# Context attention on one core: heads and maxima moved by transfers, batches interleaved over one another, mask and maximum in one vector call

## The chip, the cores and the metric

The kernel runs on one core of a Trainium2 chip. The metric is the device time of one execution in microseconds; lower is better. Engines are named as in the profile: PE is TensorE (matmul), PEld its weight loads, DVE is VectorE, ACT is ScalarE, POOL is GpSimd, SP is SyncE, whose queue issues the transfers here.

## The reference

Eight batches of 256 tokens of 128 features pass through four levels, each an attention and a feed-forward part. Four of the attentions have 16 heads of 8 features over 256 queries and 256 keys; three take keys and values from a context, one is causal over its own tokens. They are what the change touches.

```python
# level 1: keys and values are the context, a mask per batch
scores = jnp.einsum('bqhd,bkhd->bhqk', q, k)
scores = jnp.where(mask == 0, jnp.float32(-1e+20), scores)
attn = jax.nn.softmax(scores / jnp.float32(E ** 0.5), axis=3)
out = jnp.einsum('bhqk,bkhd->bqhd', attn, v).reshape(b, l, e)
out = out @ W_out.T + b_out
# level 2: the same with projected q, k, v of each head and a mask over keys alone
# level 3: projected q, k, v, logits + mask * -1000000000.0, one mask for all batches
# level 3, feed-forward part: causal attention with rotary tables over its own tokens
```

## The kernel before

The program is a list of stages with a barrier after each (`run_stage`). Inside a stage every engine has its own instruction list, and the order of work is written out by hand with semaphores. The activations lie transposed in SBUF: `C.XT`, 128 features by 2048 tokens. There is no planner.

The attentions of 16 heads share one function, `attend` (L788). It is called four times, here called L1, L2, L3x and L3f in the order of the program. L1 has a mask per batch, L2 a key mask that is one more row of K (`A.key_mask`), L3x a mask in float32 that is taken in three bfloat16 parts (three masks), L3f the causal mask. Before each call `split_parts` (L749) writes Q and K as three bfloat16 parts each to DRAM (`qk_parts`).

In `attend` a batch is worked in eight slices of two heads. SP stacks the products of the parts as rows: `QS` and `KS` hold 48 rows per head (49 with the key mask), one head at partitions 0 to 63 and one at 64 to 127, in two buffers. A batch takes 48 transfers of 16 KB, in two halves of four slices (52 with the key mask). For every pair of heads TensorE runs a first pass with the queries on the partitions (`pass_a`, L886), adds the mask by a product with an identity (L891), and DVE takes the row maxima (`maximum`, L994). Once a batch's 16 maxima are there, DVE splits their negative into three bfloat16 parts (`split_max`), TensorE turns them (L934) and ACT copies them (`NMT`, L1056). The second pass has the keys on the partitions (`pass_b`, L906), adds the turned mask (L909) and, with a selecting matrix `sel`, the negative maxima (L913). ACT takes the exponential of two heads at a time (L1062). `values` (L928) multiplies it with the values `VB`, each head with a column of ones so that the sum comes along; two heads stand in two groups of 32 columns. POOL copies the values into `VB` (L860).

Four heads at a time fill a bank, ACT copies it (`keep_out`, L1069), and 16 matmuls with 0/1 matrices (`place_out`, L944) bring the heads and their sums to their features. DVE inverts the sums (L1010) and multiplies (L1014), TensorE projects (L950), DVE adds the result to `XT` (L1019).

The first pass of batch n+1 runs beside the second pass of batch n. Batches 2 to 5 are hardware loops over two batches on every engine. Before the first load SP waits for four fills of `QS` and `KS` with ones (L985 to L988). The vector call that the new version uses for the maximum, `tensor_tensor_reduce`, is in the kernel already, in the feed-forward part of level 2 (L1815); there, too, transfers from SBUF to SBUF bring `VP` from `VV` (L1607).

Of the kernel before, what the change touches and what calls it, by code (L numbers as in the profile page):

```python
# [14 lines left out]
P = 128  # L15
# [772 lines left out]
def attend(nc, C, A):  # L788

    KR = ROWS + (1 if A.key_mask is not None else 0)

    LOADS = 4 * sum(n for _, n, _, _ in STACK) + (2 if A.key_mask is not None else 0)
    VW = 32
    HG = NG // 2

    def body(stacked00, stacked01, stacked10, stacked11, consts_in, ones_set, v_staged, a_ready, a_max, nm_ready, nm_turned, nm_kept, b_ready, p_ready, pv_done,
             o_kept, o_placed, o_normed, inverted, y_ready, added, own):
        stacked = ((stacked00, stacked01), (stacked10, stacked11))
        with ExitStack() as s:
            sb = sbuf(nc, s)
            QS, KS = sb("QS", [P, 2, NG, S], BF16), sb("KS", [P, 2, NG, S], BF16)
            sel = sb("selm", [P, NH, P], BF16)
            place = sb("place", [P, 4, 2, P])
            VB = sb("VB", [P, 2, 2, NH, VW])
            mx = sb("mx", [P, 2, NH])  # L810
            nm = sb("nm", [P, 2, 2, 4, NH], BF16)
            nr = sb("nr", [P, 2, NH])
            NMT = sb("NMT", [P, 2, S], BF16)
            PT = sb("PT", [P, 2, 2, 2, S])
            OH = sb("o_heads", [P, 2, 2, S])
            rec = sb("rec", [P, S])
            oT = sb("oT", [P, S])
# [3 lines left out]

            bankO, bankT = C.ps[6], C.ps[7]
            NMP = bankA[0][:, 0:S // 2].bitcast(BF16)

            @block.sync
            def _(sp):
                for r in (0, 64):
                    sp.dma_start(sel[r:r + 48, :, :], C.c["max_rows"]).then_inc(consts_in, 16)
                sp.dma_start(place[:, :, :, :], C.c["head_places"]).then_inc(consts_in, 16)
                sp.wait_ge(ones_set, 1)  # L830

                def load(t, p, half):
                    done = stacked[p][half]
                    G = slice(half * HG, half * HG + HG)
                    for s0, n, qp, kp in STACK:
                        for hh in range(2):

                            rows = slice(64 * hh + HD * s0, 64 * hh + HD * (s0 + n))
# [4 lines left out]
                    if A.key_mask is not None:  # L843
                        for hh in range(2):
                            sp.dma_start(KS[64 * hh + ROWS:64 * hh + ROWS + 1, p, G, :], A.key_mask(t)).then_inc(done, 16)
# [1618 lines left out]
```

## Time and profile before

| | |
|---|---|
| median of 3 runs | 4729.24 us (4727.98 to 4732.92) |
| the profiled execution, its own time | 4726.6 us |
| its span in the profile | 4724.8 us |
| busy | PE 3782.6 (80%), DVE 2910.2 (62%), ACT 2276.9 (48%), POOL 1339.6 (28%) |
| mean granted TensorE clock | 0.876 of full speed |
| the four calls of `attend`, first second pass to end | 478.7 to 696.2, 956.1 to 1151.8, 3798.9 to 4116.5, 4262.3 to 4480.6 us |

A row of a stretch begins with its start and end and its length in us, then gives for PE, PEld, DVE, ACT and POOL the busy time and the number of instructions, then the granted TensorE clock as a part of full speed, the busy share of the 16 DMA engines and what they moved in GB/s. A row of a timeline has the start and the busy time in us, the engine, the line, the operation with what it writes and reads, the number of instructions merged into it, and in brackets the idle time before it and what ended it. SPq is the SP queue at the issue of a transfer. Matmuls overlap one another, so the price of a group is the distance to the start of the next.

### The profile page before, as it was taken

Reading aid. Unit: us, or ns where it says so; the run is one execution under the profiler, and the core shown is the slowest. Engines: PE = TensorE matmul, PEld = TensorE weight load, DVE = VectorE, ACT = ScalarE, POOL = GpSimd, SP = SyncE. Lnnn points to the kernel's source line nnn. Section 1 sums busy time; section 2 is a strip of 40 time slices with the busy share of each in tenths; the row PEclk is TensorE's granted clock in tenths of the full one; section 3 lists DMA queues with packets and bytes.
Section 4 is the critical chain, followed back from the end, with each engine's and each line's share of the span. In section 5 each row is a group of like instructions: output and inputs, shape, how many; then the busy total and the mean of one; then the engine's idle time right before and its main releaser. Section 6 shows DMA issues by size and latency. Waiting matters only on the chain. (4 is left out here: it accounts for less than half of the span.)

```text
span 4724.8 us, 71694 instructions
## 1 busy us (share of the span) xinstructions
PE 3782.6 (80%) x22866; PEld 2297.9 (49%) x22866; DVE 2910.2 (62%) x7820; ACT 2276.9 (48%) x5144; POOL 1339.6 (28%) x913
## 2 busy tenths in 40 slices
PE   4952992377899699789969988996998499939978
PEld 3730330133577377557737755773775134313445
DVE  4456448654787588678758867875886433364433
ACT  1011331133687488568738866884886222223321
POOL 0000000000564366256526634652663000000000
PEclk6555996688899899999989999998999799969989
DMA  0001100110000000000000000000000100011000
GB/s 19 0 5 63 30 15 5 43 35 24 21 5 5 26 5 5 21 8 5 5 25 5 4 22 8 5 5 25 4 5 3 46 22 20 7 50 30 17 27 9
DMA packets 134485, 80.46 MB, mean 17 GB/s; under 512 B 57834, under 2 KB 125304, under 8 KB 134140
## 3 DMA queue, kind: packets, MB, share of 16 engines
q1 hardware_dynamic: 134140, 76.22, 5.6%
q8 instruction: 173, 2.83, 0.3%
q14 instruction: 172, 1.41, 0.1%
HBM read 56.12 MB, written 13.64 MB: 15 GB/s over the span
## 5 line engine op out<-in xcount | busy, mean ns | idle before, releaser
L1642 PE MATMUL psum<-Wqkv,xs 128*128 128x512 f32 x1152 | 634.5, 639 | 97.2 <-DVE xs L1757 64.9
L994 DVE TENSOR_REDUCE mx<-psum 128x2 f32<-128x512 f32 x512 | 332.9, 688 | 520.4 <-PE psum L891 427.0
L1865 POOL TENSOR_TENSOR t<-qk,TB 128x512 f32<-128x512 f32 x384 | 568.2, 1501 | 58.1 <-ACT sqk L1892 58.1
L1815 DVE CUSTOM_DVE_ANT_0 sml<-psum,win,nrq 128x160 f32<-128x160 f32 (+1 forms) x1536 | 471.6, 363 | 179.9 <-PE psum L1666 177.4
L1944 ACT ACTIVATE el<-sml,nml 128x160 f32<-128x160 f32 (+1 forms) x1536 | 510.0, 408 | 51.3 <-DVE nml L1815 49.6
L1062 ACT ACTIVATE PT<-psum 128x1024 f32<-128x1024 f32 x256 | 261.6, 1024 | 491.4 <-PE psum L913 491.3
L1870 POOL TENSOR_TENSOR t<-t,t 128x1024 f32<-128x1024 f32 x192 | 458.2, 2386 | 16.2 <-DVE t L1767 1.2
L1688 PEld LDWEIGHTS psum<-VV,pO 128*128 128x128 f32 x3072 | 379.2, 192 | 57.2 <-issue 37.3
L1688 PE MATMUL psum<-VV,pO 128*128 128x65 f32 x3072 | 389.1, 270 | 6.6 <-ACT pO L1959 6.1
L1873 POOL TENSOR_TENSOR t<-t,rt 128x512 f32<-128x512 f32 x192 | 205.7, 1072 | 659.7 <-DVE rt L1780 659.2
L145 POOL TENSOR_TENSOR xc<-xc,y 128x512 f32<-128x512 f32 x64 | 92.6, 1467 | 934.3 <-ACT y L159 934.3
L860 POOL COPY VB<-VA 128x144 f32 (+1 forms) x64 | 18.2, 321 | 1058.3 <-PE psum L928 817.8
L1666 PE MATMUL psum<-kTl,qTl 64*128 64x160 f32 (+1 forms) x3072 | 293.8, 310 | 0.0
L1666 PEld LDWEIGHTS psum<-kTl,qTl 64*128 64x128 f32 x3072 | 210.7, 186 | 138.0 <-issue 128.0
L1891 ACT ACTIVATE qk<-psum 128x512 f32<-128x512 f32 x384 | 228.9, 596 | 97.5 <-PE psum L1642 97.4
L1642 PEld LDWEIGHTS psum<-Wqkv,xs 128*128 128x128 f32 x1152 | 183.9, 199 | 167.3 <-DVE xs L1757 69.9
L1767 DVE TENSOR_TENSOR t<-qk,TA 128x1024 f32<-128x1024 f32 x192 | 262.7, 1368 | 0.0
L928 PE MATMUL psum<-PT,VB 128*32 128x256 f32 x2048 | 261.3, 393 | 1.3 <-ACT PT L1062 0.7
L886 PE MATMUL psum<-KS,QS 48*128 48x256 bf16 (+1 forms) x1024 | 107.8, 292 | 189.4 <-DMA KS<-qk_parts 93.9
L1674 PE MATMUL psum<-ident,el 128*128 128x128 f32 x1536 | 240.3, 280 | 22.5 <-ACT el L1944 13.6
L1959 ACT ACTIVATE pO<-psum 128x512 f32<-128x512 f32 x384 | 229.4, 597 | 58.4 <-PE psum L1674 58.3
L1764 DVE TENSOR_REDUCE n<-sqk 128x16 f32<-128x1024 f32 x192 | 233.2, 1215 | 34.7 <-ACT sqk L1892 34.7
(473 smaller groups left out, 7121.4 us busy)
## 6 DMA issues: line engine op xcount, KB each, us to landing
qk_parts<-parts SPq DMA_DIRECT2D x24, 512.0 KB, 2.6
QS<-qk_parts SPq DMA_DIRECT2D x768, 16.0 KB
KS<-qk_parts SPq DMA_DIRECT2D x768, 16.0 KB
Wqkv<-in_L_ffn_Wqkv_dram SPq DMA_DIRECT2D x18, 512.0 KB, 4.5
VP<-VV SPq DMA_DIRECT2D x192, 32.5 KB, 1.9
Wo<-in_L_ffn_Wo_dram SPq DMA_DIRECT2D x6, 512.0 KB, 6.3
mi<-in_mask_Bx1xSxS_ik_dram SPq DMA_DIRECT2D x1, 2048.0 KB
place<-in_head_places_dram SPq DMA_DIRECT2D x4, 512.0 KB, 4.4
```

Of the source, the lines that this page charges most:

```text
L928: mm = nc.tensor.matmul(out, VB[:, p, kt, h, :], PT[:, sl % 2, x, kt, :], start=(kt == 0), stop=(kt == 1), skip_group_check=True)
L994: nc.vector.tensor_reduce(mx[:, :, h], bankA[h % 2][:, :].rearrange("p (t k) -> p t k", t=2), AX.X, ALU.max).then_inc(a_max, 1)
L1062: nc.scalar.activation(PT[:, sl % 2, :, :, :].rearrange("p x t s -> p x (t s)"), bankB[sl % 2], ACT.Exp, scale=A.scale).then_inc(p_ready, 1)
L1642: nc.tensor.matmul(F[:, :], xs[:, u // 2 % 2, u % 2 * P:(u % 2 + 1) * P], Wqkv[:, w:w + CH], start=True, stop=True).then_inc(p_full, 1)
L1666: mm = nc.tensor.matmul(SC[c % 2][:, hh, x * W:(x + 1) * W], qT[r, p, 2 * c + x, :], kT[r, p, 2 * c + x, k0:KW], start=(x == 0), stop=True ...
L1674: mm = nc.tensor.transpose(SC[c % 2][:, 0, k * P:(k + 1) * P], e[:, c % 2, k, WIN:KW], C.ident[:, :])
L1688: mm = nc.tensor.matmul(bankO[:, k * (LD + 1):(k + 1) * (LD + 1)], pO[:, c % 2, k, :], VV[:, u % 3, 4 * c + k, :], start=(k == 0), stop=(u ...
L1767: nc.vector.tensor_tensor(t1[:, u % 2, :, H, :], qk[:, :, H, :], TA[:, u % 2, :, :].unsqueeze(2).to_broadcast([P, 2, HH, LD]), ALU.mult).t ...
L1815: last = nc.vector.tensor_tensor_reduce(sm[:, c % 2, k, 0:W], SC[c % 2][:, hh, x * W:(x + 1) * W], win[:, u % 2, 0, KW - W:KW], nrq8[:, u ...
L1865: nc.gpsimd.tensor_tensor(t2[:, :, H, d * H2:(d + 1) * H2], qk[:, :, H, (1 - d) * H2:(2 - d) * H2], TB[:, u % 2, :, d * H2:(d + 1) * H2].u ...
L1870: nc.gpsimd.tensor_tensor(t, t, t2[:, :, H, :], ALU.add).then_inc(t2_ready, 1)
L1944: last = nc.scalar.activation(e[:, c % 2, k, KW - W:KW], sm[:, c % 2, k, 0:W], ACT.Exp, scale=-1.0, bias=nm[:, c % 2, k:k + 1])
```

## The change

`attend` is written anew, and its four callers prepare for it:

- The stacking of Q and K uses four buffers and loads a whole batch at once: 24 transfers (26 with the key mask), of 32 KB each.
- Maxima: the split into parts is done by POOL. After turning and copying, six transfers write the parts into three more rows of `QS`, which meet rows of ones in `KS`; the selecting matmuls go.
- The mask of the first pass is no longer added by TensorE. DVE adds mask and takes the maximum in one call per 256 keys (`tensor_tensor_reduce`), two calls per head. Without a mask (L2) it stays one reduction per head.
- `values` takes four heads at a time in four groups of 32 columns, straight from `VA`, which has eight columns of ones per head. POOL's copies go.
- The heads and their sums go to their features by 32 transfers per batch from SBUF to SBUF (`oraw`, `osum`); the placing matmuls go.
- In L3f the parts of the causal mask that hide everything are not computed, and ACT's exponential covers 768 of 1024 columns.
- All batches are written out, without hardware loops, in a new order: the last first passes of batch n+1 and the first of n+2 run beside the second pass of n, head by head.

The core of the diff:

```diff
-    VW = 32
-    HG = NG // 2
+    KB = KR + 3
+    NP = 4
+    SPAN = P + S if A.causal else 2 * S
...
+                def load(n):
+                    p = n % NP
+                    parts = lambda w: C.qk_parts[w, :, :, n * S:(n + 1) * S].rearrange("k (g x d) t -> x k d g t", x=2, d=HD)
+                    sp.wait_ge(ones_set, SETS * (p + 1))
+                    sp.wait_ge(half_set, SETS * (p + 1))
+                    if n >= NP:
+                        sp.wait_ge(b_ready, 8 * (n - NP) + 8)
+                    for s0, count, qp, kp in STACK:
+                        for x in range(2):
+                            for k in range(count):
+                                rows = slice(64 * x + HD * (s0 + k), 64 * x + HD * (s0 + k + 1))
+                                sp.dma_start(QS[rows, p, :, :], parts(0)[x][qp]).then_inc(stacked[p], 16)
+                                sp.dma_start(KS[rows, p, :, :], parts(1)[x][kp + k]).then_inc(stacked[p], 16)
...
+                def place_max(n):
+                    sp.wait_ge(nm_kept, n + 1)
+                    for x in range(2):
+                        for k in range(3):
+                            row = 64 * x + KR + k
+                            sp.dma_start(QS[row:row + 1, n % NP, :, :], NMT[(3 * x + k) * NG:(3 * x + k + 1) * NG, n % 2, :]).then_inc(m_placed, 16)
+
+                def place_out(n, half):
+                    sp.wait_ge(o_kept, 2 * n + half + 1)
+                    if n >= 2:
+                        sp.wait_ge(o_normed, n - 1)
+                    for g in range(2):
+                        for j in range(4):
+                            h = 8 * half + 4 * g + j
+                            sp.dma_start(oraw[HD * h:HD * (h + 1), n % 2, :], OH[32 * j:32 * j + HD, half, g, :]).then_inc(o_placed[half], 16)
+                            sp.dma_start(osum[HD * h:HD * (h + 1), n % 2, :], OH[32 * j + HD:32 * j + 2 * HD, half, g, :]).then_inc(o_placed[half], 16)
+
+                load(0)
+                load(1)
+                load(2)
+                place_max(0)
+                for n in range(B):
+                    if n >= 1:
+                        place_out(n - 1, 1)
+                    if n + 3 < B:
+                        load(n + 3)
+                    place_out(n, 0)
+                    if n + 1 < B:
+                        place_max(n + 1)
+                place_out(B - 1, 1)
...
+                def pass_b(n, sl):
+                    p = n % NP
+                    if sl == 0:
+                        pe.wait_ge(m_placed, 96 * (n + 1))
+                    if 8 * n + sl >= 2:
+                        pe.wait_ge(p_ready, 8 * n + sl - 1)
...
+                            out = bankO[32 * j:32 * j + 32, q % 2 * S + q0:q % 2 * S + S]
+                            mm = nc.tensor.matmul(out, A.VA[:, 2 * n + kt, 2 * HD * h:2 * HD * h + 32], PT[:, (2 * q + j // 2) % 4, j % 2, kt * S:(kt + 1) * S - q0], start=(kt == 0), stop=(kt == 1), skip_group_check=True)
...
+                for n in BATCHES:
+                    values(n - 1, 2)
+                    pass_a(n + 1, 5)
+                    pass_a(n + 1, 6)
+                    values(n - 1, 3)
+                    pass_a(n + 1, 7)
+                    pass_b(n, 0)
+                    pass_a(n + 1, 8)
+                    project(n - 2)
+                    pass_a(n + 1, 9)
+                    pass_b(n, 1)
+                    pass_a(n + 1, 10)
+                    pass_b(n, 2)
+                    pass_a(n + 1, 11)
+                    pass_b(n, 3)
+                    pass_a(n + 1, 12)
+                    pass_a(n + 1, 13)
+                    values(n, 0)
+                    pass_a(n + 1, 14)
+                    pass_b(n, 4)
+                    pass_a(n + 1, 15)
+                    pass_b(n, 5)
+                    pass_a(n + 2, 0)
+                    values(n, 1)
+                    pass_a(n + 2, 1)
+                    pass_b(n, 6)
+                    pass_a(n + 2, 2)
+                    pass_b(n, 7)
+                    pass_a(n + 2, 3)
+                    turn_max(n + 1)
+                    pass_a(n + 2, 4)
...
+                    if A.seen is None:
+                        last = nc.vector.tensor_reduce(mx[:, n % 2, :, x, g], bankA[x].rearrange("p (t k) -> p t k", t=2), AX.X, ALU.max)
+                    else:
+                        for t in range(2):
+                            keys = P if A.causal and t == 0 else S
+                            last = nc.vector.tensor_tensor_reduce(seen[:, x, t, 0:keys], bankA[x][:, t * S:t * S + keys], A.seen(n)[:, t, 0:keys], 1.0, -3e38, ALU.add, ALU.max, accum_out=mx[:, n % 2, t, x, g:g + 1])
...
+                for n in BATCHES:
+                    residual(n - 2)
+                    for i in range(12, 16):
+                        maximum(n + 1, i)
+                    normalise(n - 1)
+                    for i in range(0, 12):
+                        maximum(n + 2, i)
...
+                for n in range(B):
+                    pool.wait_ge(a_max, 16 * n + 16)
+                    if n >= 1:
+                        pool.wait_ge(nm_turned, n)
+                    m = mx[:, n % 2, :, :, :]
+                    st.then(nc.gpsimd.tensor_scalar(neg[:, :, :, :], m, -1.0, None, ALU.mult))
+                    st.then(nc.gpsimd.tensor_copy(nm[:, :, :, 0, :], neg[:, :, :, :]))
...
+                for n in BATCHES:
+                    keep_max(n + 1)
+                    weights(n, 7)
+                    weights(n + 1, 0)
+                    weights(n + 1, 1)
+                    keep_out(n, 1)
+                    weights(n + 1, 2)
+                    weights(n + 1, 3)
+                    weights(n + 1, 4)
+                    weights(n + 1, 5)
+                    keep_out(n + 1, 0)
+                    weights(n + 1, 6)
```

Steps of batches that don't exist are left out of these lists. `normalise` waits for both halves of `place_out`, takes one reciprocal of 256 columns from `osum` and multiplies `oraw` with it. DVE fills the ones of rows 96 to 127 buffer by buffer, POOL those of rows 32 to 63. The callers fill `VA` with eight columns of ones per head instead of one.

## Rows read from the trace of the kernel before

**Rows 1.** Stretches: the four calls, from the first second pass to the end.
```profile
478.70:696.20 217.50, 214.91 (x1646) 89.27 (x1646) 99.76 (x185) 77.79 (x88) 3.46 (x12) 0.99 0.08 23
956.10:1151.80 195.70, 165.56 (x1406) 84.57 (x1406) 98.83 (x186) 77.09 (x87) 3.45 (x12) 0.90 0.10 28
3798.90:4116.50 317.60, 315.11 (x2126) 135.70 (x2122) 102.89 (x185) 77.75 (x87) 3.45 (x12) 0.99 0.06 16
4262.30:4480.60 218.30, 215.79 (x1646) 89.40 (x1646) 99.76 (x185) 77.75 (x87) 3.56 (x12) 0.98 0.08 23
```

**Rows 2.** Stretches: one steady batch of L1 and one of L3x.
```profile
533.10:560.40 27.30, 27.30 (x213) 11.42 (x213) 13.91 (x26) 9.78 (x12) 0.57 (x2) 1.00 0.11 30
3880.30:3920.80 40.50, 40.50 (x277) 17.54 (x277) 14.36 (x26) 9.76 (x11) 0.58 (x2) 1.00 0.07 20
```

**Rows 3.** Timeline of PE, one slice of two heads in L1.
```profile
565.22 0.39 PE L886 MATMUL psum<-KS,QS 48*128 48x256 bf16 x4
565.54 0.60 PE L891 MATMUL psum<-MQ,identb 128*128 x2
566.08 1.06 PE L928 MATMUL psum<-PT,VB 128*32 128x256 f32 x8
567.07 0.39 PE L906 MATMUL psum<-QS,KS 48*128 48x256 bf16 x4
567.39 0.60 PE L909 MATMUL psum<-MK,identb 128*128 x2
567.93 0.39 PE L913 MATMUL psum<-NMT,selm 48*128 48x256 bf16 x4
```

**Rows 4.** Timeline of the SP queue, L2, the batches written out.
```profile
932.93 0.30 SPq L841 DMA_DIRECT2D QS<-qk_parts  x1
933.27 0.30 SPq L842 DMA_DIRECT2D KS<-qk_parts  x1
933.62 1.41 SPq L845 DMA_DIRECT2D KS<-key_bias  x2
```

**Rows 5.** SP queue, SBUF to SBUF in level 2's feed-forward part, and its landing.
```profile
1258.51 2.52 SPq L1607 DMA_DIRECT2D VP<-VV  x4
...
DMA to landing us min/median/max: 1.9/1.9/3.0
```

**Rows 6.** Timeline of the SP queue, a load into 8 partitions.
```profile
877.97 0.28 SPq L1209 DMA_DIRECT2D w<-in_L_xattn_Wv_dram  x1
```

**Rows 7.** Timeline of DVE, two of four calls in level 2's feed-forward part.
```profile
1340.50 0.35 DVE L1815 CUSTOM_DVE_ANT_0 sml<-psum,win,nrq 128x128 f32<-128x128 f32 x1
1340.78 0.08 DVE L1815 DVE_READ_ACCUMULATOR2_ANT nml<- 128x1 f32 x1
1340.78 0.35 DVE L1815 CUSTOM_DVE_ANT_0 sml<-psum,win,nrq 128x128 f32<-128x128 f32 x1
```

**Rows 8.** Timeline of the end of L1.
```profile
687.38 1.02 ACT L1062 ACTIVATE PT<-psum 128x1024 f32<-128x1024 f32 x1 [1.15 <-PE psum L913]
...
689.45 3.72 PE L944 MATMUL psum<-o_heads,place 128*128 128x256 f32 x16
689.56 0.60 ACT L1069 ACTIVATE o_heads<-psum 128x512 f32<-128x512 f32 x1 [1.16 <-PE psum L928]
693.21 1.77 DVE L1010 RECIPROCAL rec<-psum 128x128 f32<-128x128 f32 x2 [9.69 <-PE psum L944]
695.01 0.42 DVE L1014 TENSOR_TENSOR oT<-psum,rec 128x256 f32<-128x256 f32 x1
...
696.23 0.48 DVE L1019 SCALAR_TENSOR_TENSOR XT<-psum,bo_t,XT 128x256 f32<-128x256 f32 x1 [0.79 <-PE psum L950]
```

**Rows 9.** The first pass of batch 0 alone in L1: its stretch, one mask.
```profile
456.00:480.00 24.00, 14.22 (x56) 2.56 (x56) 11.43 (x22) 0.38 (x1) 0.00 (x0) 0.50 0.17 48
...
459.30 1.04 PE L891 MATMUL psum<-MQ,identb 128*128 128x512 bf16 x2
```

**Rows 10.** Timeline of the start of L1: a fill with ones, the first load.
```profile
438.06 1.76 DVE L985 MEMSET QS<- 32x2048 f32 x1 [1.08 <-PEq L57]
...
446.54 0.29 SPq L841 DMA_DIRECT2D QS<-qk_parts  x1
```

More of the change, by code:

```diff
@@ L1071, in batch @@
-                def batch(n, p, after):
-                    for sl in range(8):
-                        weights(n, sl)
-                        if sl == 4:
-                            keep_out(n, 0)
-                    keep_out(n, 1)
-                    if after is not None:
-                        keep_max(after, 1 - p)
-                keep_max(0, 0)
-                batch(0, 0, 1)
-                batch(1, 1, 2)
-                with act.Fori(1, B // 2 - 1) as i:
-                    batch(i * 2, 0, i * 2 + 1)
-                    batch(i * 2 + 1, 1, i * 2 + 2)
@@ L1086, in _ @@
-                batch(B - 2, 0, B - 1)
-                batch(B - 1, 1, None)
-    run_stage(nc, ["stacked00", "stacked01", "stacked10", "stacked11", "consts_in", "ones_set", "v_staged", "a_ready", "a_max", "nm_ready", "nm_turned", "nm_kept", "b_ready", "p_ready",
-                   "pv_done", "o_kept", "o_placed", "o_normed", "inverted", "y_ready", "added", "own"], body)
+                    if not known(n):
+                        return
+                    i = 8 * n + sl
+                    act.wait_ge(b_ready, i + 1)
@@ L1259, in l2_xattn @@
         A.scale = float(E) ** -0.5
-        A.key_mask = lambda t: C.key_bias[bass.ds(t, 1), :].unsqueeze(1).to_broadcast([1, NG // 2, S])
-        A.masks = None
+        A.key_mask = lambda t: C.key_bias[t:t + 1, :].unsqueeze(1).to_broadcast([1, NG, S])
+        A.causal, A.seen, A.masks = False, None, None
         attend(nc, C, A)
@@ L1325, in l3_xattn @@
         A.key_mask = None
-        A.masks = [(lambda b, k=k: A.MQ[:, k, :, :].rearrange("p t s -> p (t s)"), lambda b, k=k: A.MK[:, k, :, :].rearrange("p t s -> p (t s)")) for k in range(3)]
+        A.causal = False
+        A.seen = lambda b: A.MF[:, :, :]
+        A.masks = [lambda b, k=k: A.MK[:, k, :, :].rearrange("p t s -> p (t s)") for k in range(3)]
         attend(nc, C, A)
@@ L2357, in l3_ffn @@
             A.key_mask = None
-            flat = lambda m: m[:, :, :].rearrange("p t s -> p (t s)")
-            A.masks = [(lambda b: flat(A.MQ), lambda b: flat(A.MK))]
+            A.causal, A.masks = True, None
+            A.seen = lambda b: A.MQ[:, :, :]
             attend(nc, C, A)
@@ L2382, in causal_masks @@
     rows = lambda m: np.ascontiguousarray(m.reshape(2, P, S).transpose(1, 0, 2))
-    return rows(hidden), rows(hidden.T)
+    return rows(hidden)
 def program(nc, ins, consts, out, stages):
@@ L2411 @@
 STAGES = [l0_xattn, l0_ffn, l1_xattn, l1_ffn, l2_xattn, l2_ffn, l3_xattn, l3_ffn]
-def head_places():
-    out = np.zeros((P, 4, 2, P), np.float32)
-    for h in range(NH):
-        row, feature = 32 * (h % 4), HD * h
-        out[row:row + HD, h // 4, 0, feature:feature + HD] = np.eye(HD)
-        out[row + HD, h // 4, 1, feature:feature + HD] = 1.0
-    return out
 def constants():
```

395 lines of the change are left out of this document (166 added, 229 removed).

## The prediction, made before the changed kernel ran

> **What bounds the kernel now.** I read the page first for the shares of the engines (TensorE leads), then cut the span into the four calls of `attend`, since the change touches little else. Counted from the first second pass to the end they take 217.5, 195.7, 317.6 and 218.3 us [rows 1], 949 of 4724.8. In the first, third and fourth TensorE is busy 99% of the time at full clock; DVE is at about 46% or less, ACT at 36%. The steady batch shows it bare: 27.3 us with 27.3 us of TensorE, 40.5 with 40.5 where there are three masks [rows 2]. So work taken off TensorE is worth its full time there, until something else ends last. The second call is at 85% and clock 0.90: it already waits in part for transfers, since its SP queue issues 52 per batch. Then I looked for the next bound: the timeline of TensorE gives the price of each piece [rows 3], that of SP the price of one issue [rows 4 to 6], those of DVE and ACT the rest [rows 7, 8].
>
> **What leaves TensorE.** One pair of heads takes 2.93 us: first pass 0.31, its mask 0.54, values 0.99, second pass 0.32, its mask 0.54, added maxima 0.23 [rows 3]. The mask of the first pass and the added maxima go: 0.77 x 8 = 6.2 us per batch. The 16 placing matmuls, 3.72 us in a row [rows 8], go. Values of four heads stand side by side in four column groups. Two now stand so and cost 0.99; four cost 0.99 if all run at once and 1.98 if only two do. I take 0.99 (4.0 us per batch, 4 calls), since what is asked of the array is only a wider form of what it does. The Trainium skill (TensorEngine Tiling, Tiling Modes) lists 128x32 as four independent tiles; by it the 4.0 stands, without it 7.9. TensorE then has per batch 16 x 0.3 (first pass, now head by head) + 8 x 0.86 + 4.0 + 0.9 (transposes, projection) = 16.6 us with one mask. Two more masks cost (40.5 - 27.3) / 16 = 0.83 per pass [rows 2], so three make 16.6 + 8 x 0.83 = 23.2; the calls without a full mask have about 13.
>
> **What the vector call costs DVE.** `tensor_tensor_reduce` appears in the trace with 128 columns from PSUM: starts lie 0.27 us apart, its accumulator read included [rows 7]. For 256 columns I add 128 at the same slope, about 0.40; the bounds are 0.27 and 0.54. Two per head, 16 heads: 12.8 us, plus reciprocal 1.77, product 0.42, residual 0.48 [rows 8]: 15.5 us. ACT keeps 8 x 1.02 + 2 x 0.60 + 0.4 = 9.8. The maxima's split moves to POOL: six calls on 32 elements; the nearest it shows are copies of 144 elements at 0.57 us for two [rows 2], so 6 x 0.29 = 1.7, bounds 0.6 and 6, hidden under SP's list below. None of these is the longest.
>
> **What SP now has to issue.** Per batch: 24 stacking transfers (26 with key mask) instead of 48 (52), 6 that write the maxima into rows of QS, and 32 that place the heads: 62. Unrolled, one QS/KS issue follows the last after 0.344 us over a burst (0.35 between the last of one and the next start in [rows 4]). For the new ones, SBUF to SBUF, 8 partitions, one piece each, there is no equal row. By shape the nearest is 0.28-0.30 us busy for 8 rows [rows 6], the same as QS. By route the nearest is VP from VV, 0.63 each [rows 5], but it has 32 partitions with 4 pieces of 260 bytes. I take 0.344 and keep 0.63 as the other end. The maxima go to one partition, as key_bias does (0.70, [rows 4]): between 0.34 and 0.63 I take 0.5. A transfer lands 1.9 us after its issue starts [rows 5], 1.6 after it ends.
>
> **The loop that closes.** SP's order for batch n is place_out(n-1,1), load(n+3), place_out(n,0), place_max(n+1). The second pass of n+1 waits for place_max(n+1). ACT keeps the second half of n only after two exponentials of n+1, and SP's next place_out(n,1) waits for that; the next load is queued behind it. So every batch pays the whole SP list and then, with SP idle: landing 1.6, two second passes with what lies between them, two exponentials, the copy 0.60. SP's list is 32 x 0.344 + 24 x 0.344 + 6 x 0.5 = 22.3 us (L2: 23.6). TensorE stands idle for some 10 us before each of these starts. Where it worked in bursts between waits (59% busy) the granted clock was 0.50, that is 1.2 GHz, and a mask pair took 1.04 [rows 9], against 0.60 at full clock [rows 3]; a pass of 0.32 becomes 0.6. I therefore price the gap cold: 1.64 + 0.6 + 0.7 + 0.6 + 1.64 on TensorE, then 1.1 + 0.6: with landing 8.4 us; warm it is 6.1. The Trainium skill (TensorE: Matmul & The Clock Gate, Part 1) says an idle array falls back to half rate until it has been busy again; by it 8.4, against it 6.1. Without a mask 6.4, causal 6.2 (its exponential has 768 of 1024 columns), three masks 8.5 (little idle, so nearly warm).
> Full iteration T (n = 1 to 4): L1 30.7, L2 30.0, L3x 30.8, L3f 28.5. Iterations 0, 5, 6 have no load or no first placing: L1 22.4, L2 20.4, L3f 20.2; in L3x TensorE's 23.2 and the chain to the sixth exponential end later than SP, 27. The last batch, from its first second pass: second half kept, 16 more transfers behind 16 others, landing, reciprocal, product, projection, residual: 26.5, 25, 29, 25.
> Sums, 3 short + 4 full + last: L1 216.5 (before 217.5, so -1), L2 206 (195.7: +10.5), L3x 233 (317.6: -84.4), L3f 199.6 (218.3: -18.7). Together -93.6.
>
> **Starts.** Before, SP issues the first load only after four fills of 1.76 us, at 446.54 [rows 10], and the second pass begins at 478.7. After, one quarter of such a fill is enough: first load at 439.2, 8.3 us of issues, landing 1.6, first pass of 16 x 0.80 + 0.6 on DVE's pace, POOL 1.7 and turn 1.1, place_max 3.0 + 1.6: 470, so -8.7. In L2 the queued loads of batches 1 and 2 hold place_max back (78 issues): -4; L3x -10.7, L3f -10. Wider fills of VA cost about +1.5 in three stages. Sum -29.
> Total: -93.6 - 29 = -123. The profiled execution takes 4726.6 (span 4724.8 and 1.8 around it): 4604. The median is 2.6 higher: 4606.
>
> **The rivals.** *SBUF to SBUF issues cost 0.63.* For it: VP and key_bias, two unlike shapes that both cost about 0.6 [rows 4, 5]. Against: every other transfer of 8 rows [rows 6]. Then each of seven iterations grows by 32 x 0.29 + 0.8 = 10 us, in four stages 280, less 13 hidden in L3x, plus 14 x 4 in the last batches and 3 at the starts: +326, 4932. It decides from 0.344 + 0.29 x 123/326 = 0.45 us per issue upwards: above that the kernel is slower. The Trainium skill (Trainium Kernel Development and Optimization, Key Constraints) says issuing from several engines saves the sequencer's issue time only; here that time is the bound, and only SP issues. *A load of 64 pieces issues slower than one of 32.* The same 0.63 on 24: 7 x 4 x 4 = +112: about 4718, no change. Against: 8 rows of one piece and 8 of four cost alike. *Gaps stay warm and the maxima issue at 0.34:* -64, 4543. *SP is not the bound*, because the list overlaps the gap more than I read: iterations of 20 as in the short ones, -9 x 16: 4460. *Only two column groups run at once:* shows in L3x alone, +12.
>
> **Chances.** The forecast with its warm and cold ends, 4540 to 4690: 0.60. Issues at 0.63: 0.22. Something between the two prices, 4700 to 4870: 0.06. Slow loads: 0.05. SP not the bound: 0.07. Faster by over 0.2% (9.5 us, about what a measurement of this kernel tells from no change) 0.70, within 0.04, slower 0.26. The likeliest case's own range is 4540 to 4690; to leave out no more than two in ten the whole must reach the slow issue: 4540 to 4935.
>
> **What would show it.** SP busy for most of each `attend`, TensorE at 50 to 60% there, with its longest wait on the DMA of QS; SP's spacing in the head placings (0.34 or 0.63 settles the main rival); a batch of about 30 us in L1, L2 and L3x while loads last and 20 to 27 at the end; clock below 1 in L1; DVE's pair of calls at 0.80. The prediction is wrong if the placings cost other than 0.34, or if TensorE waits for DVE and not for the transfers.

## The result, and the profile after

The changed kernel takes 5001.99 us (median of 4 runs, 4996.51 to 5014.33), the kernel before beside it 4730.32 (4727.98 to 4732.92): a ratio of 1.058, 95% interval 1.056 to 1.060. It is slower by 272 us, where 4606 us, faster by 123, had been forecast with a range of 4540 to 4935. The profiled execution took 4996.5 us for a span of 4994.7.

The page's busy shares come first, then the two groups that the new attention passes belong to. The idle time and what ended most of it stand behind the last bar.

```profile
PE 3512.1 (70%) x20777; PEld 2150.7 (43%) x20818; DVE 2884.8 (58%) x8748; ACT 2253.1 (45%) x5144; POOL 1386.1 (28%) x1061
...
L915 PE MATMUL psum<-QS,KS 51*128 51x256 bf16 (+2 forms) x1024 | 175.5, 349 | 373.1 <-DMA QS<-NMT 371.7
L886 PE MATMUL psum<-KS,QS 48*128 48x256 bf16 (+2 forms) x1024 | 231.7, 358 | 264.9 <-DVE mx L1004 90.2
```

TensorE is rid of 270 us of work (it had been busy for 80% of the span) and now stands still for 373 us ahead of the second passes. What ends that wait is the transfer of the maxima into QS. The four calls and one full batch of each, in the columns of [rows 1, 2]:

```profile
479.80:786.70 306.90, 165.57 (x1118) 54.44 (x1134) 99.30 (x440) 75.90 (x87) 9.92 (x42) 0.64 0.14 20
1051.70:1347.80 296.10, 129.85 (x1006) 51.43 (x1006) 88.50 (x128) 72.75 (x87) 9.92 (x42) 0.57 0.15 21
3992.00:4316.90 324.90, 201.04 (x1367) 77.21 (x1390) 98.26 (x440) 76.17 (x87) 9.93 (x42) 0.77 0.14 19
4455.30:4750.50 295.20, 142.00 (x1262) 68.21 (x1262) 85.45 (x440) 61.85 (x87) 9.91 (x42) 0.57 0.12 21
...
549.40:591.70 42.30, 22.45 (x147) 7.34 (x148) 14.65 (x67) 9.50 (x12) 1.42 (x6) 0.62 0.20 27
1119.10:1160.40 41.30, 18.90 (x134) 7.18 (x132) 12.99 (x19) 9.21 (x12) 1.42 (x6) 0.50 0.22 27
4071.40:4116.80 45.40, 29.30 (x178) 10.60 (x180) 14.48 (x67) 9.56 (x12) 1.42 (x6) 0.73 0.20 24
4523.60:4564.40 40.80, 20.31 (x165) 9.47 (x165) 12.53 (x67) 7.83 (x11) 1.42 (x6) 0.54 0.17 27
```

The calls take 1223.1 us together against 949.1 in [rows 1]: +274. All the rest of the execution takes 3773.4 against 3777.5. So the whole loss lies inside the four calls. A full batch is 40 to 45 us long, in every call, whatever TensorE (19 to 29 us) and DVE (12.5 to 14.7) have to do in it. That sameness says that something common to the four sets the pace. It is SP's list, the transfers that SP issues in one batch. This is the batch of 549.4 to 591.7 in L1 on the SP queue; the 24 loads are shortened to their first and last, the heads' 32 placings to six:

```profile
554.51 0.64 SPq L855 DMA_DIRECT2D o_raw<-o_heads  x1
555.20 0.64 SPq L856 DMA_DIRECT2D o_sum<-o_heads  x1
...
564.55 0.62 SPq L856 DMA_DIRECT2D o_sum<-o_heads  x1
565.29 0.40 SPq L835 DMA_DIRECT2D QS<-qk_parts  x1
...
573.40 0.32 SPq L836 DMA_DIRECT2D KS<-qk_parts  x1
573.82 0.64 SPq L855 DMA_DIRECT2D o_raw<-o_heads  x1
...
583.19 0.62 SPq L855 DMA_DIRECT2D o_raw<-o_heads  x1
583.86 0.62 SPq L856 DMA_DIRECT2D o_sum<-o_heads  x1
584.53 4.36 SPq L846 DMA_DIRECT2D QS<-NMT  x6
```

From 554.51 to 588.89 SP never pauses. A placing of a head follows the last after 0.667 us (583.86 less 583.19), where the forecast had 0.344; a maximum takes 0.68 (median start to start) where it had 0.5; a load 0.35, as forecast. 32 x 0.667 + 24 x 0.35 + 6 x 0.68 is 33.8 us, and then SP waits 7.95 us for the copy of the second half: 41.8, of 42.3 measured. What the wait (the gap, below) is made of stands on ACT and PE. The first three rows are the beginning of that batch, the last is its end, which is the beginning of the next one's gap:

```profile
549.36 1.02 ACT L1074 ACTIVATE PT<-psum 128x1024 f32<-128x1024 f32 x1 [17.71 <-PE psum L923]
552.98 1.02 ACT L1074 ACTIVATE PT<-psum 128x1024 f32<-128x1024 f32 x1 [2.60 <-PE psum L923]
553.90 0.59 ACT L1082 ACTIVATE o_heads<-psum 128x512 f32<-128x512 f32 x1
...
590.08 0.61 PE L915 MATMUL psum<-QS,KS 51*128 51x256 bf16 x4 [13.41 <-DMA QS<-NMT]
```

The maxima land 1.2 us after SP's last issue has ended (588.89 to 590.08); second pass, exponential, second pass, exponential and the copy follow, and only then may SP place the next half. TensorE stands idle for 13.4 us there, and for 11.3 to 13.0 us ahead of the other second passes of L1 up to 633 us.

### The profile page after: what moved, and what is told of

Same layout as the page of the kernel before. It is cut to its first block and busy times, and to the rows that moved or that the text cites. A ratio compares the mean times of both kernels' runs of the same rounds, so it can differ in the third digit from the quotient of the medians.

```text
span 4994.7 us, 66990 instructions
## 1 busy us (share of the span) xinstructions
PE 3512.1 (70%) x20777; PEld 2150.7 (43%) x20818; DVE 2884.8 (58%) x8748; ACT 2253.1 (45%) x5144; POOL 1386.1 (28%) x1061
## 5 line engine op out<-in xcount | busy, mean ns | idle before, releaser
L1074 ACT ACTIVATE PT<-psum 128x1024 f32<-128x1024 f32 (+1 forms) x256 | 245.3, 969 | 683.4 <-PE psum L923 361.2
L915 PE MATMUL psum<-QS,KS 51*128 51x256 bf16 (+2 forms) x1024 | 175.5, 349 | 373.1 <-DMA QS<-NMT 371.7
L886 PE MATMUL psum<-KS,QS 48*128 48x256 bf16 (+2 forms) x1024 | 231.7, 358 | 264.9 <-DVE mx L1004 90.2
L886 PEld LDWEIGHTS psum<-KS,QS 48*128 48x128 bf16 (+1 forms) x1024 | 60.7, 106 | 457.8 <-DVE mx L1004 180.2
L915 PEld LDWEIGHTS psum<-QS,KS 51*128 51x128 bf16 (+1 forms) x1024 | 74.3, 114 | 414.5 <-DMA QS<-NMT 382.8
```

The source lines that it names most:

```text
L886: mm = nc.tensor.matmul(bankA[x][:, t * S:t * S + keys], QS[r, n % NP, g, t * P:(t + 1) * P], KS[r, n % NP, g, 0:keys], start=True, stop=T ...
L915: mm = nc.tensor.matmul(bank[:, x, kt * S:(kt + 1) * S - q0], KS[r, p, sl, kt * P:(kt + 1) * P], QS[r, p, sl, q0:S], start=(kt == 0), stop ...
L1074: nc.scalar.activation(PT[:, sl % 4, :, 0:SPAN], bankB[sl % 2][:, :, 0:SPAN], ACT.Exp, scale=A.scale).then_inc(p_ready, 1)
```

## The experiments

All times are medians with the runs' extremes in brackets, all ratios against the kernel before on the same chip in the same hours (its medians are 4730.0 to 4733.0). The name of each run stands in brackets. Batches or iterations are counted from one first second pass to the next.

**The route of the placings** (dram_source). The 32 transfers of a batch read rows of a tensor in DRAM instead of o_heads in SBUF. Rows, pieces and waits stay; the attention's values are then not those of the heads.

```
-  sp.dma_start(oraw[HD*h:HD*(h+1), n % 2, :], OH[32*j:32*j + HD, half, g, :])
+  sp.dma_start(oraw[HD*h:HD*(h+1), n % 2, :], src[HD*h:HD*(h+1), :])
```

> The 32 placing transfers of a batch read 8 rows of 1 KB from DRAM instead of from the heads in SBUF (the values that reach the projection are then not the heads'; all else, the number, shapes, waits and landings of the transfers, stays). Theory A, the route sets the price of an issue: their spacing falls from 0.667 to about 0.34 us, a full iteration in L1 from 42.3 to about 31.5, the kernel to about 4670 us. Theory B, the shape (8 partitions, one piece) or their place in the queue sets it: spacing 0.66, time 5000.

Measured: 4688.08 us (4681.68 to 4697.13), 0.992 (0.989 to 0.994). It is 314 us less than the changed kernel, from a change of where 32 equal transfers read. The SP queue:

```profile
588.52 0.29 SPq L857 DMA_DIRECT2D o_sum<-in_ctx_dram  x1
588.86 0.29 SPq L856 DMA_DIRECT2D o_raw<-in_ctx_dram  x1
589.20 0.29 SPq L857 DMA_DIRECT2D o_sum<-in_ctx_dram  x1
589.53 4.06 SPq L846 DMA_DIRECT2D QS<-NMT  x6
```

Placings now stand 0.338 apart. The four full batches of each call take 31.5, 31.2, 33.2 and 29.8 us on average, in the order of the calls, against 30.7, 30.0, 30.8 and 28.5 forecast. But for its maxima (0.68 us) this is the kernel that the prediction had described, and it is faster by 0.8%.

**The price by itself** (probe). The kernel before with one more stage ahead of it, in which SP, and then ACT, issue bursts of eight transfers of one form each.

> The kernel before with one stage more at its start, which issues bursts of eight transfers of eleven forms on the SP queue and two on the ACT queue. Theory A: SBUF to SBUF costs 0.6 to 0.67 us an issue in every shape from 8 to 128 rows, DRAM to SBUF and SBUF to DRAM 0.28 to 0.35 at 8 rows. Theory B: 8 rows of one piece cost the same from either side. Writing one partition in one piece from DRAM: 0.6 if the single partition is what made key_bias dear, 0.34 if it was its repeated source.

The kernel ran once with that stage, in 4808.78 us. Each row is one burst of eight. In order: SBUF to DRAM, DRAM to SBUF, SBUF to SBUF (8 rows of 1 KB each), SBUF to SBUF with 16 rows, DRAM to one partition in one piece, 8 rows of DRAM folded into one partition, DRAM to DRAM, and on the ACT queue DRAM to SBUF and SBUF to SBUF:

```profile
25.45 2.69 SPq L232 DMA_DIRECT2D pr_dram<-pr_src  x8
29.15 2.63 SPq L232 DMA_DIRECT2D pr_dst<-pr_dram  x8
32.91 5.54 SPq L232 DMA_DIRECT2D pr_dst<-pr_src  x8
39.62 4.97 SPq L232 DMA_DIRECT2D pr_dst<-pr_src  x8
...
65.12 2.27 SPq L232 DMA_DIRECT2D pr_dst<-pr_dram  x8
...
73.01 5.14 SPq L232 DMA_DIRECT2D pr_dst<-pr_dram  x8
79.57 5.03 SPq L232 DMA_DIRECT2D pr_dram<-pr_dram  x8
85.86 2.94 ACTq L243 DMA_DIRECT2D pr_dst<-pr_dram  x8
89.94 5.38 ACTq L243 DMA_DIRECT2D pr_dst<-pr_src  x8
```

Between DRAM and SBUF an issue costs 0.34 us either way. Within SBUF, or within DRAM, it costs 0.63 to 0.67, with 8, 16, 32 or 128 rows and with 64 bytes or 1 KB each (32, 128 and 64 bytes lie in the bursts left out: 0.63, 0.64 and 0.67). Folding eight rows into one partition costs 0.64 from DRAM too, a single piece 0.29. The queue makes no difference. So in these bursts the price goes by the pair of memories and by whether the rows are folded, not by size. This also fits the two dear rows of before: VP from VV is SBUF to SBUF [rows 5]; key_bias comes from DRAM, but goes in several pieces into one partition [rows 4], and the folded burst is the nearest to it.

**Fewer placings** (one_per_head). Values and ones stand interleaved in VA, so that a head's values and sums leave in one transfer of 16 rows: 16 per batch instead of 32.

```
-  sp.dma_start(oraw[HD*h:HD*(h+1), n % 2, :], OH[32*j:32*j + HD, half, g, :])
-  sp.dma_start(osum[HD*h:HD*(h+1), n % 2, :], OH[32*j + HD:32*j + 2*HD, half, g, :])
+  sp.dma_start(oboth[HD*h:HD*(h+1), n % 2, :, :], OH[32*j:32*j + 2*HD, half, g, :])
```

> Values and ones alternate in VA, so that a head's 16 rows (value, sum) go by one transfer of 16 rows to one tile with two columns blocks: 16 placing transfers a batch instead of 32, the same bytes. Theory A, a fixed price of 0.667 us per SBUF to SBUF transfer: 10.7 us less in each of 28 iterations and as much in the last batches, about 4690 us, level with the kernel before. Theory D, the price grows with rows: a transfer of 16 rows costs 1.3 us and the time stays at 5000.

Measured: 4708.34 us (4700.50 to 4711.75), 0.995 (0.993 to 0.997). Halving the number does what halving the price did, some 20 us apart: the cost is per issue.

**Fewer maxima** (max_in_two). Three rows per transfer, two transfers instead of six.

```
-  for k in range(3): sp.dma_start(QS[row + k:row + k + 1, ...], NMT[(3*x + k)*NG:(3*x + k + 1)*NG, ...])
+  sp.dma_start(QS[row:row + 3, ...], NMT[3*x*NG:3*(x + 1)*NG, ...])
```

> The changed kernel with the six transfers of the maxima made two (3 rows each instead of 1). If every issue of such a route costs 0.67 us whatever its rows, each list is 4 x 0.67 = 2.7 us shorter; there are 8 lists in each of 4 calls, so 32 x 2.7 = 86 us less, about 4916. If the price went by rows, 6 x 0.67 would stay and the time would be 5002. If SP's list were not the bound, it would also stay.

Measured: 4939.22 us (4932.27 to 4944.34), 1.044 (1.043 to 1.046): 63 us less than the changed kernel, 86 expected. The two issues lie 0.80 us apart, not 0.67, so a list shrinks by 4.1 - 1.6 = 2.5 us, 80 in all; where the other 17 stayed was not followed. The batch of L1 shown above shrank from 42.3 to 39.9. Still the price is per issue far more than per row.

**The order of SP's list** (loads_last). The load of batch n+3 is issued after the maxima of n+1 instead of ahead of the placings, so that it falls into the gap.

```
   place_out(n - 1, 1)
-  load(n + 3)
   place_out(n, 0)
   place_max(n + 1)
+  load(n + 3)
```

> SP issues load(n+3) after place_max(n+1) instead of before place_out(n,0); nothing else changes. Theory A, the loop is SP's list from place_out(n-1,1) to place_max(n+1) plus a gap of 8.6 us in which SP idles: the 8.4 us of load issues move into the gap, full iterations in L1 fall from 42.3 to 34, as short as those without a load; 16 of them, about 134 us: 4868. Theory C, the transfers' data on the DMA engines, not the issues, sets the pace: the same bytes in another order, 5000 within 1%.

Measured: 4902.42 us (4900.96 to 4905.16), 1.036 (1.034 to 1.039): 100 us less. Full batches of L1 take 34.2 us instead of 42.3, the 8.4 us of a load less:

```profile
545.93 0.60 PE L915 MATMUL psum<-QS,KS 51*128 51x256 bf16 x4 [3.52 <-DMA QS<-NMT]
580.13 0.60 PE L915 MATMUL psum<-QS,KS 51*128 51x256 bf16 x4 [3.58 <-DMA QS<-NMT]
```

This shows the form of the loop, list plus gap: placings and maxima 25.4 us, and behind them the gap of 7.95, in which the load of 8.4 us now runs; 25.4 + 8.4 is 33.8. The gap is filled, and SP is busy throughout.

**The start** (hold_back). SP waits for the first load to land before it issues the second.

```
   load(0)
+  sp.wait_ge(stacked[0], 16 * LOADS)
   load(1)
```

> The changed kernel with one wait added: SP begins the second load only when the first has landed. In the changed kernel the first load was issued from 438.34 to some 447 us and landed only at 453.8, with 48 more transfers issued behind it. Theory A (later transfers share the engines with the first ones): it lands at about 449, the first second pass starts some 4 to 5 us earlier in each of the four calls, 15 to 20 us in all, about 4984. Theory B (a load of 64-piece transfers takes that long by itself): it lands at 454 again, the others come later, and the time is 5002 or a little more.

Measured: 5014.30 us (5009.35 to 5020.10), 1.060 (1.058 to 1.062). The first pass starts at 454.66 for a first issue at 439.2, in the changed kernel at 453.79 for 438.34:

```profile
453.79 0.61 PE L886 MATMUL psum<-KS,QS 48*128 48x256 bf16 x4 [19.18 <-DMA KS<-qk_parts]
```

```profile
454.66 0.61 PE L887 MATMUL psum<-KS,QS 48*128 48x256 bf16 x4 [19.22 <-DMA KS<-qk_parts]
```

15.5 us from first issue to landing in both. As a whole the run is 12 us slower than the changed kernel. The transfers queued behind the first load do not slow it; a load of 24 transfers of 64 pieces (768 KB) takes that long by itself, which is 51 GB/s. The 4.7 us lost at the start of L1 are the data's time, not SP's.

**All three that help, and the next bound** (short_list). One transfer per head, maxima in two, load last; the maxima of batch 0 also ahead of the third load.

> Three edits together: one transfer per head (16 instead of 32), the maxima in two, the load of the next batch last in SP's order (place_max(0) also ahead of the third load). Placing list per iteration 16 x 0.63 + 2 x 0.67 = 11.4 us, the load (8.3 us) falls into the gap of 8.6 us. If the loop is list plus gap: some 20 to 22 us; but the chain from the first second pass of a batch to its sixth exponential (15.5 us, from iterations without a load) plus 8 issues (5.0), maxima (1.4) and landing (1.6) gives 23.5 in L1 and 21 in L2 and L3f, and L3x is held by TensorE near 27. Sum against one_per_head (4708): L1 and L2 about 7 us less in 4 iterations each, L3f 8, L3x 5, and 2 to 3 less in the other three: 4708 - 108 - 30 = about 4570. If TensorE at the low clock becomes the bound: 4620.

Measured: 4549.26 us (4546.64 to 4557.36), 0.962 (0.960 to 0.964). The list besides the load is 16 x 0.63 + 2 x 0.79 = 11.7 us, and a batch of L1 or L2 takes 24 to 26 while loads last. What is waited for has changed:

```profile
PEld psum L884 <- DMA KS<-qk_parts: 17.5, 5, 4.4
PE psum L884 <- DMA KS<-qk_parts: 15.0, 5, 3.9
...
PE psum L913 <- DMA QS<-NMT: 5.8, 2, 5.3
```

Between 500 and 650 us TensorE stands five times for the late load (15.0 us in all, longest 3.9) and twice for the maxima. The waits of a first pass for the maxima of DVE (6.9 us in all) are not shown. Two versions went at the late load. In the first (max_first) the maxima are placed ahead of the first half of the heads, the load behind both, and the second load waits for the first to land:

```
   place_out(n - 1, 1)
-  place_out(n, 0)
   place_max(n + 1)
+  place_out(n, 0)
   load(n + 3)
```

> As short_list, with two changes of order: the maxima of the next batch are placed ahead of the first half of this batch's heads (so 8 issues leave the chain to the next second pass, replaced by the wait for one more exponential), and the second load waits until the first has landed. The chain is then 15.5 + 1.9 + 1.4 + 1.6 = 20.4 us in L1 instead of 23.5: 3 us in 28 iterations less what L3x cannot give, 60 us, and 15 at the starts if those transfers share: about 4500. If the order does not matter (TensorE bound at the low clock): as short_list within 10 us.

Measured: 4624.06 us (4612.73 to 4626.45), 0.977 (0.975 to 0.979), 75 worse than short_list where 50 less was expected. Batches without a load became short (15.2 and 12.2 us at the end of L1 and L2), those with one became 30, with TensorE waiting up to 11.5 us for KS<-qk_parts: the load starts 5 us later and lands some 6 us after its last issue. The run makes two changes at once, so the held-back second load has some part in the 75 us; in hold_back the same wait cost 12. The second version (four_ahead) loads one batch further ahead:

```
-  load(n + 3)
+  load(n + 4)
```

> As short_list (4549), but after the maxima of batch n+1 SP loads batch n+4 instead of n+3 (all four buffers are filled at the start). In short_list TensorE stood 3.3 to 5 us per batch before a first pass of L885 whose load had landed 6.5 us after its last issue. If that lateness is what holds those batches, it goes: about 3 us in 5 or 6 iterations of three calls and 1 in L3x, some 50 to 60 us, about 4495. If the chain from second pass to second pass (23 us with 16 issues of 0.63) is as long anyway, 4540 to 4550.

Measured: 4540.60 us (4522.35 to 4544.07), 0.959 (0.957 to 0.962). The wait for the load goes, and little with it: 9 us instead of 50. One of the waits that took over stands on DVE:

```profile
535.40 0.42 DVE L1003 CUSTOM_DVE_ANT_0 seen<-psum,MQ 128x256 f32<-128x256 f32 x1
535.75 0.08 DVE L1003 DVE_READ_ACCUMULATOR2_ANT mx<- 128x1 f32 x1
539.81 1.75 DVE L1011 RECIPROCAL rec<-o_both 128x256 f32<-128x256 f32 x1 [3.98 <-DMA o_both<-o_heads]
541.60 0.42 DVE L1015 TENSOR_TENSOR oT<-o_both,rec 128x256 f32<-128x256 f32 x1
```

The reciprocal heads DVE's queue and waits 3.98 us for the placings; the maxima of the batch after next stand behind it, and TensorE's next first pass behind those. So it was put five heads later (normalise_later):

```
-  normalise(n - 1)
-  for i in range(0, 12): maximum(n + 2, i)
+  for i in range(0, 5): maximum(n + 2, i)
+  normalise(n - 1)
+  for i in range(5, 12): maximum(n + 2, i)
```

> As four_ahead (4541), with VectorE's reciprocal and product of batch n-1 five heads later in its order. In four_ahead VectorE stood 4.0 us ahead of the reciprocal waiting for the heads' transfers, TensorE 4.6 us behind it for the maxima. If this head-of-queue wait now holds the loop, 3 to 4 us go in 6 iterations of three calls: 4470 to 4490. If the chain through placings and exponentials is as long by itself: 4541 within 10 us.

Measured: 4546.54 us (4542.25 to 4547.36), 0.961 (0.959 to 0.962): no gain. DVE waits for no transfer any more, and TensorE waits for the maxima instead (seven times between 500 and 650 us, 24.9 in all). By these rows what is left is the ring through second passes, exponentials, copy, the transfer of the maxima and back. This is argued from the waits; no run took the ring apart further.

**A second issuer** (two_issuers). As four_ahead, but ACT issues the second half's eight placings behind its own copy.

> As four_ahead, but the eight transfers of each batch's second half of heads are issued by ScalarE behind its copy, and no longer by SP. ScalarE's own work is some 9.5 us of a batch of 24, and 8 issues of 0.665 are 5.3 us more, ahead of its third exponential. If SP's issue time holds the loop, 5.2 us per iteration go and the time is 4400 to 4450. If the chain through the exponentials holds it, the 5.3 us on ScalarE come on top of it: 28 x 3 to 5 us more than four_ahead, 4600 to 4640.

Measured: 4647.76 us (4640.07 to 4649.53), 0.983 (0.981 to 0.985), 107 more than four_ahead.

```profile
565.33 0.59 ACT L1078 ACTIVATE o_heads<-psum 128x512 f32<-128x512 f32 x1
565.95 5.66 ACTq L1086 DMA_DIRECT2D o_both<-o_heads  x8
571.71 3.07 ACT L1070 ACTIVATE PT<-psum 128x1024 f32<-128x1024 f32 x3 [5.79 <-issue]
```

ACT's exponentials wait 5.8 us behind its issues, and those are in the ring. SP issues eight transfers less, and the ring pays for them. The Trainium skill (Trainium Kernel Development and Optimization, Key Constraints) says that issuing from several engines saves the sequencer's issue time alone. This run agrees so far as the second queue gained nothing else, and the row shows what its issues cost on an engine with work of its own: 5.79 us.

**The low clock** (warm_gap). The changed kernel with 56 matmuls more (overwritten later) ahead of each batch's second passes.

```
+  for k in range(56): nc.tensor.matmul(bank[:, 0, 0:S], KS[0:KR, p, 0, 0:P], QS[0:KR, p, 0, :], start=True, stop=True)
   pe.wait_ge(m_placed, 96 * (n + 1))
```

> The changed kernel, with 56 matmuls of 256 columns (their results are overwritten) issued ahead of each batch's second passes, while TensorE stands idle for 11 to 13 us waiting for the maxima's transfers. They take 6 us at full clock and 12 at half. If TensorE's low clock is part of the gap, as the prediction had it (8.4 against 6.1 us), 2.3 us per iteration go in the three calls where it is low: 21 x 2.3 = 48 us, about 4955, and the granted clock of the iterations rises. If the clock does not matter to the loop, since SP's list holds it: 5002. If the extra matmuls end after the maxima have landed: up to 3 us more per batch, 5060.

Measured: 5014.12 us (5011.15 to 5015.48), 1.060 (1.058 to 1.062). The matmuls fill the wait, but they do not keep the clock. The stretches of one batch, the last figure but two being the clock:

```profile
578.50:580.50 2.00, 2.00 (x20) 1.54 (x17) 0.78 (x4) 0.00 (x0) 0.00 (x0) 0.72 0.64 62
580.50:582.50 2.00, 2.00 (x21) 1.73 (x19) 0.00 (x0) 0.00 (x0) 0.00 (x0) 1.00 0.22 28
582.50:584.50 2.00, 2.00 (x14) 1.47 (x13) 0.00 (x0) 0.00 (x0) 0.00 (x0) 0.63 0.06 12
584.50:587.40 2.90, 2.89 (x14) 1.68 (x12) 0.00 (x0) 0.00 (x0) 0.00 (x0) 0.50 0.06 13
...
593.00:598.00 5.00, 5.00 (x20) 1.75 (x20) 2.19 (x11) 2.20 (x3) 0.00 (x0) 0.50 0.00 0
```

TensorE is busy without a break from 570.9 to 587.4, the extra matmuls running from 578.7 on. The clock was 0.50 from 570 to 578.5, rises to 1.00 and falls back to 0.50, all within that busy stretch (21 matmuls in 2 us, then 14 in 2.9). Since the clock of the second passes was not raised, the run says nothing of what a full clock would give; SP's gap stayed at 7.95 us and the batch at 42.3. The same matmuls, 32 of them, in normalise_later (later_and_warm):

> normalise_later with 32 such extra matmuls (3.4 us at full clock, 6.9 at half) ahead of each batch's second passes. If the low clock stretches the six slices between the first second pass and the sixth exponential (15.5 us where 6 x 1.6 would do at full clock), 2 to 4 us go per iteration in three calls: 40 to 80 us less than normalise_later. If not, the same or up to 60 us more, since the extra matmuls then only stand in the way of other work of TensorE.

Measured: 4569.48 us (4545.79 to 4590.78), 0.966 (0.961 to 0.970). L1 ran at 19 to 29 us a batch, L3x mostly at 30 to 32 instead of 25 to 28. It is no gain, and it leaves the clock's share open too.

**One part of the change alone.** First the kernel before with its loops written out and nothing else (before_unrolled), then that kernel with mask and maximum in one vector call, and no transfer added (vector_mask_alone).

> The kernel before with the batch loops written out, nothing else. If the loops of the engines cost nothing where TensorE is busy all the time: 4730 within 0.3%; in the second call, where transfers are waited for, at most 10 us less.

Measured: 4709.50 us (4703.67 to 4712.40), 0.996 (0.995 to 0.997). L1, L3x and L3f keep their 27.3, 40.5 and 27.3 us a batch; L2 falls from 23 to 28 to an even 20.1. Its exponentials span 153.3 us instead of 185.7, while the whole gained 20.5; the rest was lost again behind it, some 7 us between the end of L2 and L3x and 6 at the start of L3x. No run looked for the cause.

```
-  mm = nc.tensor.matmul(bankA[x][:, :], C.identb[:, :], A.masks[k][0](n), start=False, stop=(k == NM - 1))
-  nc.vector.tensor_reduce(mx[:, :, h], bankA[h % 2][...], AX.X, ALU.max)
+  for t in range(2):
+      nc.vector.tensor_tensor_reduce(seen[:, h % 2, t, :], bankA[h % 2][:, t*S:(t + 1)*S], A.seen(n, t), 1.0, -3e38, ALU.add, ALU.max, accum_out=mx[:, t, h:h + 1])
```

> The unrolled kernel before with one part of the change alone: in the first pass the mask is added and the maximum taken by two vector calls of 256 columns per head, and TensorE's mask matmuls of that pass go. TensorE loses 8 x 0.54 = 4.3 us per batch in the first and fourth calls and 8 x (0.54 + 1.66) = 17.6 in the third; VectorE has 16 x 0.69 = 11 us for the maxima, well under TensorE's 23. No transfer is added. If TensorE is the bound in those calls and stays it: -34 -34 -140, about 4520. If VectorE's longer calls end last between two first passes: 4600 to 4650. If it gives nothing: 4730.

Measured: 4578.56 us (4575.83 to 4581.50), 0.968 (0.967 to 0.970), 131 less than the unrolled one. A batch of L1 and one of L3x:

```profile
550.80:574.90 24.10, 23.62 (x200) 10.64 (x196) 15.37 (x74) 9.75 (x12) 0.58 (x2) 1.00 0.13 35
3845.40:3875.80 30.40, 30.40 (x229) 13.86 (x228) 15.39 (x75) 9.79 (x12) 0.58 (x2) 1.00 0.10 26
```

TensorE stays the bound at full clock (busy for 23.62 of 24.10 and 30.40 of 30.40 us). 27.3 became 24.1, 3.2 less where 4.3 was expected, and 40.5 became 30.4. The expectation had 17.6 us for L3x by a slip (it should have been 8 x (0.54 + 0.83) = 11.0; 10.1 were measured); with 11.0, and counted from 4709.5, it gives 4553. The vector call is a good part of the change, and it needs nothing of the rest.

## Why the prediction was wrong, point by point

**What bounded the kernel before, and where to look next: right.** TensorE was the bound, and SP's queue is the one now.

**TensorE's savings: right, as far as single rows show.** Four column groups do run at once: 16 value matmuls take 1.0 us at full clock (1.07 busy) and 1.93 at half. TensorE is busy 22.5 us in the batch of L1 with the clock at 0.62, where 16.6 at full clock were forecast. L3x has 29.3 at 0.73 for a forecast of 23.2. These sums were not measured at full clock.

**The vector call: right, its price taken a little too high.** Calls of 256 columns lie 0.35 us apart for a forecast of 0.40. DVE has 14.7 us in a batch, 15.5 were forecast. POOL's split takes 1.8 us for 1.7.

**The price of a placing: the step that failed.** The prediction had no equal row, one likeness by shape (8 rows, 0.28 to 0.30 busy) and one by route (VP from VV, 0.63), and took 0.344. It is 0.667. The shape was the wrong likeness, the route the right one. The second dear row (key_bias) comes from DRAM; by the folded burst its reason is another one, several pieces in one partition. The rival drawn from that row, "SBUF to SBUF issues cost 0.63", with 4932 us and 22 in 100, is what happened. Its point of decision, 0.45 us, was passed by far. dram_source puts the price back and the kernel is 0.8% faster. The two likenesses contradicted each other, and the text chose by the number of rows where two columns, one for source and destination memory and one for pieces folded into one partition, would have sorted all four prices.

**The maxima: too cheap.** 0.68 instead of 0.5, 1.1 us in each of 28 iterations, 31 us. They go from SBUF to SBUF and fold eight rows into one partition. Either alone costs 0.63 to 0.67 in probe, both together no more; which of the two sets the price here was not separated.

**The loop, list plus gap: right.** SP's wait was forecast at 8.4, 6.4, 8.5 and 6.2 us in the order of the calls; in the traces it is 7.95, 5.90, 9.4 to 11.4 and 6.46. With the measured prices put in, the full iterations would be 42.1, 41.4, 42.2 and 39.9; they are 42.0, 41.2, 44.7 and 40.4 on average. The clock of a whole batch is 0.62 in L1, 0.50 in L2 and 0.54 in L3f; what a full clock would have saved was not shown by any run.

**The short iterations: wrong, and in L1 and L3f not by the price alone.** They take 27.7 us in the first and 34.1 in the last two iterations of L1 for 22.4 forecast. Even with placings at 0.338 the last two take 27 in L1 and 24 in L3f, for 22.4 and 20.2 (L2 with 21 and L3x with 28 fit). There, and in the first iteration of L1 in the changed kernel, SP isn't busy throughout: it waits for the copy of the first half, which follows the sixth exponential, and then still has sixteen placings (eight heads) and the maxima to issue and a landing to wait for. In the last two iterations of the changed kernel the dear placings cover that wait: 21.3 + 4.1 + 7.95 is 33.4 of 34.1. The forecast had followed that chain in L3x alone.

**The starts: -29 forecast, -4 measured** (all that lies outside the calls)**.** The first load left at 438.34 as forecast (439.2) and the passes took 16.3 us of 16.2. But the load landed at 453.8 instead of 449: it is bound by its own data. The maxima issued for 4.3 us instead of 3.0 and landed 4.6 us later, not 1.6. Ahead of them stood 48 transfers of the second and third loads; with the third load behind the maxima, and two transfers in place of six, they landed 1.6 us after the last issue (473.3 to 474.9 in short_list). That fits the queue ahead of them as the cause, but two things differ.

**The account.** The calls took 1223.1 us where 855.1 were forecast, +368. The iterations hold 24 x 32 + 4 x 16 = 832 placings, at 0.323 more each 269; the maxima give 31; the four last batches take 65 more, of which 48 placings each are 62. That leaves 6 for all else, longer and hidden gaps balanced. Outside the calls it is +24.5, the starts. Together 392.5, and 4604 + 392.5 is 4996.5, the profiled execution. With the price put back the calls take 907.7 us in dram_source, 52.6 over the forecast, 31 of it the maxima.

**The range and the chances.** The rival had been worked out at 4932, and the upper end was set 3 us above it. Its own unknowns (maxima between 0.5 and 0.7, starts without gain) would have taken it to 4932 + 31 + 25 = 4988. Its sum also took 32 placings for the first iteration of each call, which has 16: 4 x 16 x 0.29 is 19 us too much.

## What to carry to other kernels

Before work of TensorE becomes many small transfers, price one issue from a transfer of the same route (SBUF to SBUF, or DRAM to SBUF, folded or not), and where two rows disagree, find the property that sorts them all. Treat the queue that issues as an engine: write down its list per iteration and the wait behind it, and move into that wait what has no reader yet, as long as it still lands in time (100 us here). Of a package, try the part that adds no transfer alone: the vector call, with the loops written out, gives 0.968, and the best version with all the moved transfers 0.959.

## What the runs showed that was not expected

- Issue prices on the SP and ACT queues: 0.34 us between DRAM and SBUF either way, 0.63 to 0.67 within one memory, 0.64 with eight rows folded into one partition, 0.29 for one piece into one partition; within SBUF no influence of 8 to 128 rows or 64 bytes to 1 KB. Three rows folded out of 24 at once cost 0.80.
- 24 transfers of 64 pieces of 512 bytes (768 KB) land 15.5 us after the first issue (changed kernel and hold_back, first load), with or without others behind them.
- In warm_gap the granted clock fell from 1.00 to 0.50 while TensorE was busy without a break. The Trainium skill (TensorE: Matmul & The Clock Gate, Part 1) ties the half rate to an idle array; by the changed kernel's batches, whose second passes run at 0.50 behind 13 us of idleness, the trace agrees. By warm_gap, whose matmuls over 48 rows kept TensorE busy for 9 us while the clock fell, it does not.
